# Moving the probability transposes behind the other TensorE work of an attention step

### What does this kernel compute?

```python
q = x @ Wq + bq
kv = x @ Wkv + bkv
k, v = jnp.split(kv, [H * DQK], axis=-1)
q = _rope(q.reshape(b, s, H, DQK).transpose(0, 2, 1, 3))
k = _rope(k.reshape(b, s, H, DQK).transpose(0, 2, 1, 3))
v = v.reshape(b, s, H, DV).transpose(0, 2, 1, 3)
scores = jnp.einsum('bhqd,bhkd->bhqk', q, k) * (1.0 / np.sqrt(DQK))
scores = jnp.where(causal[None, None], scores, -jnp.inf)
probs = jax.nn.softmax(scores, axis=-1)
out = jnp.einsum('bhqk,bhkd->bhqd', probs, v)
out = out.transpose(0, 2, 1, 3).reshape(b, s, H * DV)
return out @ Wo + bo
```

### What does the change do?

`turn_p(n + 1)` is taken from the head of a TensorE step and put between the last of the slot's items and `values(n)`. The operations, their sizes, their buffers and their waits are the same ones; the lists of the other engines are unchanged.

```diff
                     for t in range(STEPS):
                         j = STEPS * hg + t
                         n = BSTEPS * b + j
-                        if not (last and j + 1 >= BSTEPS):
-                            turn_p(n + 1, j + 1)
                         if not (last and j + 3 >= BSTEPS):
                             scores(n + 3, j + 3, g + (t + 3) // STEPS)
                         wo_bank = chunk_at(b, hg, WO, last)[1]
@@
                             bank_read(WO, g, hg, b, last)
                             pe.wait_ge(otl, 2 * g + 2)
                             out_project((hg + NG - 1) % NG, 0, wo_bank)
+                        if not (last and j + 1 >= BSTEPS):
+                            turn_p(n + 1, j + 1)
                         values(n, j, g)
```

### Where does the old version spend its time?

How to read it: one execution, slowest core, us unless ns; L and a number is a source line. 1 busy time by engine, 2 the same in 40 slices (tenths; PEclk the granted TensorE clock), 3 DMA queues, 4 the chain that set the end, 5 groups by cost and what they waited for, 6 DMA issues and landing times. The chain is left out here.

```text
span 970.4 us, 25993 instructions
## 1 busy us (share of the span) xinstructions
PE 881.7 (91%) x8761; PEld 661.6 (68%) x8761; DVE 764.8 (79%) x2079; ACT 752.9 (78%) x1990; POOL 759.5 (78%) x464
## 2 busy tenths in 40 slices
PE   3499999999999999999999999999997689999995
PEld 1276777677677667677777767677664467788884
DVE  4889888888888888888889888888887687666663
ACT  3498999989998999988999899998885356544442
POOL 3589889988997998899889889988899087245554
PEclk9699999999999999999999999999999799999998
DMA  8383333343343333333433333343375223223331
GB/s 275 85 153 68 89 67 73 81 103 80 77 94 68 67 67 92 81 79 80 103 75 67 89 67 67 80 105 83 80 222 167 65 64 104 74 36 42 47 44 9
DMA packets 74961, 84.08 MB, mean 87 GB/s; under 512 B 13264, under 2 KB 61392, under 8 KB 74576
## 3 DMA queue, kind: packets, MB, share of 16 engines
q1 hardware_dynamic: 68192, 78.19, 33.7%
q0 software_dynamic: 6640, 4.22, 3.2%
HBM read 18.43 MB, written 11.70 MB: 31 GB/s over the span
## 5 line engine op out<-in xcount | busy, mean ns | idle before, releaser
L563 ACT ACTIVATE probs<-masked,negmax 128x128 f32<-128x128 f32 (+3 forms) x512 | 290.2, 573 | 62.3 <-DVE negmax L738 61.1
L738 DVE CUSTOM_DVE_ANT_0 masked<-ps_s,causal,exp_down 128x128 f32<-128x128 f32 (+3 forms) x512 | 269.1, 545 | 45.9 <-PE ps_s L987 41.7
L746 DVE TENSOR_TENSOR pt_lo<-ps_pt,pt_hi 128x384 f16<-128x384 f32 (+1 forms) x384 | 229.9, 599 | 58.8 <-ACT pt_hi L572 54.7
L996 PE MATMUL ps_pt<-ident,probs 128*128 128x128 f32 x1280 | 218.1, 285 | 4.9 <-ACT probs L563 3.1
L987 PE MATMUL ps_s<-stack 128*128 128x128 f16 (+3 forms) x1024 | 203.1, 301 | 10.1 <-DVE wo_lo L864 9.9
L1010 PEld LDWEIGHTS ps_o<-v_parts,pt_hi 128*128 128x128 f16 x2560 | 146.7, 98 | 85.8 <-DVE pt_lo L746 28.3
L572 ACT CAST pt_hi<-ps_pt 128x384 f16<-128x384 f32 (+1 forms) x384 | 197.3, 514 | 0.8 <-PE ps_pt L996 0.8
L425 POOL TENSOR_TENSOR rot<-prod 128x1024 f32<-128x1024 f32 x62 | 147.3, 2376 | 55.3 <-issue 52.8
L1010 PE MATMUL ps_o<-v_parts,pt_hi 128*128 128x64 f16 x2560 | 163.8, 193 | 10.7 <-DVE pt_lo L746 10.5
L410 POOL TENSOR_TENSOR prod<-k_half,rope 128x1024 f32<-128x1024 f32 x64 | 150.0, 2366 | 18.3 <-ACT k_half L536 18.3
L1010 PE MATMUL ps_o<-v_parts,pt_lo 128*128 128x64 f16 x1280 | 152.4, 193 | 0.0
(11 more groups left out here) (191 smaller groups left out, 1933.8 us busy)
## 6 DMA issues: line engine op xcount, KB each, us to landing
stack<-halves SPq DMA_DIRECT2D x512, 96.0 KB, 2.2
we_raw<-w_experts_dram SPq DMA_DIRECT2D x8, 768.0 KB, 7.3
routed<-zero_row SPq DMA_DIRECT2D x1, 2515.5 KB, 16.2
rows<-routed SPq DMA_DIRECT2D x39, 64.5 KB, 1.8
xn<-xn_t SPq DMA_DIRECT2D x9, 256.0 KB, 2.7
xt_all<-xt SPq DMA_DIRECT2D x9, 256.0 KB, 2.7
rope<-rope_dram SPq DMA_DIRECT2D x1, 2048.0 KB, 10.1
xt_raw<-xt_all SPq DMA_DIRECT2D x8, 256.0 KB, 3.1
```

The costliest lines, as they stand in the source:

```text
L563: last = nc.scalar.activation(probs[u][:, cols], masked[u][:, cols], ACT.Exp, bias=negmax[:, par, i, h:h + 1], scale=-1.0, accum_out=rowsu ...
L738: last = nc.vector.tensor_tensor_reduce(out=masked[u][:, cols], in0=ps_s[:, j % 2, cols], in1=causal[:, SEQ - P * (i + 1):], scale=exp_dow ...
L746: nc.vector.tensor_tensor(pt_lo[u][:, :, :].rearrange("p k q -> p (k q)"), ps_pt[:, j % 2, 0:len(UNITS[u]) * P], pt_hi[u][:, :, :].rearran ...
L996: last = nc.tensor.transpose(ps_pt[:, j % 2, k * P:(k + 1) * P], probs[u][:, k * P:(k + 1) * P], ident[:, :])
```

### How long did it take before?

| | before |
|---|---|
| time, median of 3 runs | 974.47 us |
| profiled execution: its time / its span | 972.22 / 970.4 us |
| mean granted TensorE clock, share of full speed | 0.979 |
| 300 to 500 us (attention): TensorE busy | 192.87 us |
| 300 to 500 us: ScalarE busy | 182.62 us |
| 300 to 500 us: VectorE busy | 170.14 us |
| 300 to 500 us: GpSimd busy | 178.95 us |

### Did it help?

Slower: a run takes 3.8% more time than it did.

With the transposes behind the item the kernel takes 1011.37 us (median of 4 runs, 1010.76 to 1012.05) against 974.37 us before. The ratio is 1.0382, with a 95% interval of 1.0364 to 1.0400: 37 us slower.

A forecast was written before the change was run, and what follows sets the result against it. The prediction took attention as bound by a chain of in-order, nearly full engines. A 25 us loss less 11 us given back made it 14 us slower, 988 us, 8 times in 10 between 965 and 1012.

The forecast's parts named there:

- ScalarE is nearly full, and a new wait of it lengthens the step: Attention, 100 to 700 us: ScalarE idles almost only for row maxima, 49.2 us of 600; a new wait likely lengthens steps.
- In slot 6, behind a K projection and half of the output projection, the transposes come 0.6 us too late for ScalarE: Slot-6 step: transposes would end near 411.3 us, about 0.6 us after ScalarE wants them; before, 0.76 us to spare.
- Ordinary slots just use their slack up, and the correction products lose about 0.2 us in a group: Ordinary slots: new order just uses up slack; slots behind V and output copies lose 0.2 us for each group.
- The end of the waits for exponentials gives back 11 us: Attention: 9.6 us of TensorE waits for exponentials, scaled to the whole attention, give back 11 us.
- Sum: Whole attention: 31 groups times 0.8 us, 25 us lost, less 11 us given back: net 14 us slower, 988 us.
- The other side, earlier scores that shorten ScalarE's idle time: ScalarE's idle time before exponentials absorbs late transposes; TensorE keeps 9.6 us or more: about 963 us; chance of faster 0.23.

### Why the prediction had the direction and missed the size

The main cause of the 37 us: ScalarE turns to the first fp16 copy of the transposed probabilities (`pt_hi`) as soon as its exponentials are issued, and in the new order the transposes are not done by then. Before, the copy started 0.12 to 1.44 us after the transposes' end (means by slot); now, in 7 of the 12 slots of a group, it starts 0.04 us after it, so that it starts as soon as they are done. With TensorE's order left as it was and only this copy held back until the item was complete, the kernel took 1002.39 us against 974.27 us: this alone costs 28 us. The other part is the order on TensorE: the transposes used to fill the time in which a correction product waits for ScalarE's copy of the item. Putting the correction of slots 3 and 11 behind the late transposes gave 10 us back (1001.33 us).

Point by point. Value products are the products of the probabilities with V. A step runs from one unit's value products to the next unit's; 12 steps, or slots, are a group, and there are 32 groups. An item is what else TensorE has in a slot, a projection or the transposes of an output for instance; a correction product is a short one that stands a slot behind its item and waits for ScalarE's first copy of it.

- *ScalarE is nearly full, and a new wait of it lengthens the step.* Right that it costs time, but not in the same step. In 600 us of attention ScalarE was busy for 545.83 us before. From the instruction ahead to the start of `pt_hi` it now takes 3.16 us in a group instead of 1.11. Part of that comes back, as its wait for row maxima falls from 49.2 to 31.5 us in 600.
- *In slot 6, behind a K projection and half of the output projection, the transposes come 0.6 us too late for ScalarE.* Right in size: the start of `pt_hi` slipped by 0.54 us (0.09 to 0.63) behind the instruction ahead of it. It is paid elsewhere: step 6 itself is no longer (2.32 and 2.30 us), step 8 is longer by 0.37. Before, the value products of slots 7 and 8 had 1.14 and 0.45 us to spare after the second fp16 copy (`pt_lo`, on VectorE) that they wait for; now it is 0.40 and 0.10 us. The slack of the long steps was what kept the short step 8 short.
- *Ordinary slots just use their slack up, and the correction products lose about 0.2 us in a group.* This is the step that failed. The steps of slots 3 and 11, which have a correction product and no projection, lost 0.46 and 0.67 us, 1.13 us in a group. The estimate took into account that ScalarE's copies come later. It left out that the transposes also leave the place ahead of the correction, where they filled its wait. Moving them in slot 10 alone, the first effect, cost step 11 0.35 us; moving them in slot 11 with 9 and 10 as before, the second, cost it 0.34 us; both together cost it 0.67. Nor did the ordinary slots come out even: outside slot 6 `pt_hi` slipped by 1.51 us in a group. The forecast's own figures gave a sign of it, as two thirds of some 1.5 us of work against 0.76 us of slack leaves about 0.2 us for each such slot; and the slack, read in one slot of one group, was 0.12 to 1.44 us by slot. It also counted slots one by one, where lateness is carried from step to step: moving the transposes in slots 2, 7 and 10 alone cost 24 us, in the other nine alone 30 us, and in all twelve 37 us.
- *The end of the waits for exponentials gives back 11 us.* Near in size by luck. The steps that got shorter did so by 0.40 us in a group, 13 us in all, but nearly all of these waits had stood in slots 4 and 5. Step 5 became 0.11 us shorter; step 4 did not, as its projection now waits for a ScalarE copy (0.24 us in a group, before none). The rest came from steps 0, 1, 6, 7 and 10, where TensorE had hardly waited for exponentials; what shortened them was not tested.
- *Sum.* The loss was put at 0.8 us for a group; the lengthened steps lost 1.57 us. Less the 0.40 us gained that makes 1.17 us, 37 us in all, where 14 were forecast. The median, 1011.37 us, lies at the very edge of the stated range of 965 to 1012; that it lies inside owes more to the width of the range than to the sum.
- *The other side, earlier scores that shorten ScalarE's idle time.* The saving is there (17.7 us in 600 for the waits for row maxima) and is smaller than the new waits.

What stays open: the two parts, 28 and 10 us, were measured in different kernels, and that they add up to 38 where 37 were lost does not prove that they are independent. In step 3 they do not add up: holding `pt_hi` back lengthened it by nothing, while late transposes in slots 2, 7 and 10 lengthened it by 0.13 us. Putting the corrections of slots 3 and 11 behind the transposes gave back 10 us, where the second effect had been measured at 0.33 and 0.34 us in a group, 21 us; in half of the groups step 3 did not get shorter, and step 1 became 0.21 us longer.

### What carries over to other kernels?

When engines work through lists in order, ask of a moved operation two things: who takes its result next, and what wait it used to fill. Price the first against the slack of each consumer slot by slot, and remember that a wait need not be paid in the step where it arises: here the 0.54 us that ScalarE lost in a long step lengthened a short one two steps later. Reordering the late engine's own list need not help where both of its customers wait: letting ScalarE copy the items ahead of `pt_hi` in slots 2 and 10 cost another 15 us here.

### What did the runs show of the hardware?

A semaphore increment that TensorE executes as an instruction of its own was not held back by the products ahead of it. ScalarE's `pt_hi`, which waited for such an increment in TensorE's list, started at 411.61 us, ahead of three products that stood before the increment in TensorE's list and ran from 411.67 to 412.48 us, and the time did not change (ratio 1.0004). When the last product raised the semaphore itself, the same kind of wait cost 28 us (1002.39 us against 974.27). The Trainium skill, page "Perfetto Trace Analysis", section "Tensor Engine Instruction (MATMUL, LD_WEIGHTS)", puts the semaphore update of a product behind the acknowledgement that all its bytes are in PSUM. The timeline of the kernel with the product's own semaphore agrees in order: a product that `pt_hi` waits for starts at 455.21 us and lasts 0.38, `pt_hi` starts at 455.63. The Trainium skill's page "TensorE: Matmul & The Clock Gate", section "The mechanism", says that products end in the order of the program, so that one increment on the last is sound; no run here tests that, but whoever marks a place in TensorE's work should let a product carry the mark.
